# Alternating two heads' Gram products between the halves of TensorE's array

**Profiler page.** How to read it: one execution, slowest core, us unless ns; L and a number is a source line. 1 busy time by engine, 2 the same in 40 slices (tenths; PEclk the granted TensorE clock), 3 DMA queues, 4 the chain that set the end, 5 groups by cost and what they waited for, 6 DMA issues and landing times.

```text
span 2674.1 us, 35999 instructions
## 1 busy us (share of the span) xinstructions
PE 2428.9 (91%) x11788; PEld 1778.9 (67%) x11789; DVE 1027.1 (38%) x2941; ACT 581.7 (22%) x1794; POOL 361.2 (14%) x547
## 2 busy tenths in 40 slices
PE   5999999999999999999999999999999995899991
PEld 3777677776777677767776867686768673455550
DVE  1444435333533353335433543354335432111113
ACT  2213211221122112211231123112312231111110
POOL 1210022003200320032002200320022001000005
PEclk8979877998899889987998799879988997999996
DMA  8000000000000000000000000000000205511116
GB/s 300 1 16 1 9 16 2 16 10 16 6 12 9 16 9 9 9 16 1 17 9 16 1 17 1 25 1 17 1 25 1 101 4 181 175 59 55 63 55 208
DMA packets 33598, 100.61 MB, mean 38 GB/s; under 512 B 6365, under 2 KB 7005, under 8 KB 30782
## 3 DMA queue, kind: packets, MB, share of 16 engines
q1 hardware_dynamic: 23422, 62.15, 6.7%
q0 software_dynamic: 7712, 32.12, 3.6%
q10 hardware_dynamic: 2304, 4.20, 0.4%
HBM read 68.83 MB, written 29.62 MB: 37 GB/s over the span
## 4 chain that ended last, share of the span: by engine, by line
PE 79%; DVE 5%; issue 5%; POOL 4%; DMA 4%; ACT 2%; SPq 2%; DVEq 0%; POOLq 0%; ACTq 0%
PE ps L412 33%; PE ps L638 8%; PE ps L554 7%; PE ps L615 4%; PE ps L606 4%; PE ps L616 4%; DMA space<-routed_tokens 3%; PE ps L541 2%; PE ps L624 2%; PE ps L472 2%; PE ps L526 2%; POOL space L1332 2%; PE ps L527 1%; PE ps L542 1%; POOL space L1400 1%
## 5 line engine op out<-in xcount | busy, mean ns | idle before, releaser
L412 PE MATMUL ps<-space 128*128 128x256 f32 (+7 forms) x4720 | 1134.9, 381 | 41.4 <-issue 11.1
L412 PEld LDWEIGHTS ps<-space 128*128 128x128 f32 (+2 forms) x4720 | 778.0, 200 | 298.1 <-issue 150.9
L638 PE MATMUL ps<-space 128*128 128x512 f32 x512 | 260.7, 593 | 0.0
L1004 DVE COPY_PREDICATED space<-space,ps 128x256 f32<-128x256 uint8 x384 | 170.2, 443 | 202.9 <-PE ps L554 162.1
L554 PE MATMUL ps<-space 64*128 64x128 f32 x1536 | 242.4, 327 | 0.0
L554 PEld LDWEIGHTS ps<-space 64*128 64x128 f32 x1536 | 236.0, 241 | 0.0
L1074 DVE TENSOR_REDUCE space<-ps 128x1 f32<-128x256 f32 x256 | 108.7, 425 | 323.7 <-PE ps L617 323.7
L1297 POOL TENSOR_SCALAR space<-space 128x1 f32<-128x1 f32 (+1 forms) x80 | 16.2, 203 | 1423.5 <-DVE space L936 1087.0
L1068 DVE TENSOR_TENSOR space<-ps,space 128x256 f32<-128x256 f32 x256 | 108.6, 424 | 215.9 <-PE ps L606 215.9
L841 ACT COPY space<-ps 128x256 f32<-128x256 f32 x256 | 95.4, 373 | 440.9 <-PE ps L624 440.9
L615 PEld LDWEIGHTS ps<-space 128*128 128x128 f32 x512 | 94.7, 190 | 132.3 <-DVE space L1068 78.5
(11 more groups left out here) (168 smaller groups left out, 2314.9 us busy)
## 6 DMA issues: line engine op xcount, KB each, us to landing
space<-in_w_experts POOLq DMA_DIRECT2D x10, 1088.0 KB, 5.6
space<-routed_tokens SPq DMA_DIRECT2D x42, 256.0 KB, 2.7
routed_results<-space SPq DMA_DIRECT2D x40, 256.0 KB, 2.1
space<-in_w_experts SPq DMA_DIRECT2D x3, 2176.0 KB, 13.7
space<-in_xo SPq DMA_DIRECT2D x2, 2048.0 KB, 14.8
space<-in_x SPq DMA_DIRECT2D x8, 512.0 KB, 3.4
space<-in_ctxT SPq DMA_DIRECT2D x8, 512.0 KB, 3.4
x_scratch<-space SPq DMA_DIRECT2D x8, 512.0 KB, 2.7
```

The costliest lines, as they stand in the source:

```text
L412: last = mm(dst, a, b, start=(n == 0), stop=(n == len(pairs) - 1))
L638: mm(ps[:, 7, :], o_head[u % 2], wvo[:, h, :], start=(h == 0), stop=(h == XH - 1)).then_inc(s["out_mm"], 1)
L1004: nc.vector.copy_predicated(a, pick[:, n, :], ps[:, 2 + n // 2, (n % 2) * T:(n % 2 + 1) * T]).then_inc(s["near_picked" if n % 2 else "leve ...
```

**Old kernel.**

- time, median of 3 runs: 2666.18 us
- profiled execution, span: 2674.1 us
- TensorE (PE) busy: 2428.9 us, 91%
- VectorE (DVE) busy: 1027.1 us, 38%
- ScalarE (ACT) busy: 581.7 us, 22%
- GpSimd (POOL) busy: 361.2 us, 14%
- near Gram products, L554: 1536 instructions, 242.4 us busy
- picks, L1004: 384 instructions, 170.2 us busy
- mixing products of f = 0 to 3, L472: 256 instructions, 62.4 us busy
- chain that ended last, PE's share: 79%

**Computes.**

```python
z = tanh(xxx @ time_maa_w1).reshape(B, T, 5, 32)
mix = einsum('btfd,fdc->fbtc', z, time_maa_w2)       # the mixing products
...
w = exp(-exp(dd))                                     # the decays
def step(S, inputs):                                  # for each of 8 heads of 64 channels
    r_t, k_t, v_t, w_t = inputs
    kv = k_t[..., :, None] * v_t[..., None, :]
    out_t = einsum('bhn,bhnm->bhm', r_t, u[None, :, :, None] * kv + S)
    S = kv + w_t[..., :, None] * S
    return (S, out_t)
```

**Change tried.** The near products of a tile's two heads are issued in turn, head 0 on array rows 0 to 63 and head 1 on rows 64 to 127, into different banks. The diagonal is merged into level 0: the bonus multiplies r at even tokens and k at odd ones, so one product holds both terms, and a pick has five masks, not six. The order on TensorE and VectorE now goes by pairs of heads. The mixing products of f = 0 and 1 are issued in turn as well.

```diff
+            def mix_pair(i):
+                for k in range(KT):
+                    for f in range(2):
+                        rows = slice(DMIX * f, DMIX * (f + 1))
+                        last = mm(pair_of[f][:, k, :], w2[rows, 0, k * P:(k + 1) * P], z_a[rows], start=True, stop=True, tile_position=(DMIX * f, 0))
+                        if k == KT - 1:
+                            last.then_inc(s["mix_mm"], 1)
...
-                mix(i, 0)
-                mix(i, 1)
+                mix_pair(i)
...
+            def near_grams(i, k, b):
+
+                q = lev[(k + 1) % 2]
+                n = 2 * b + GROUPS * k
+                after(pe, "near_picked", i * (KT * GROUPS) + (n - 1 if n >= 2 else 0))
+                for level in range(2 * b, min(2 * b + 2, NEAR)):
                     for t in range(HALF):
                         o = slice(t * P, (t + 1) * P)
...
+                        for p in range(2):
+                            rows = slice(HS * p, HS * (p + 1))
+                            left, right = (ku[k % 2][rows, o], ru[k % 2][rows, o]) if level == 0 else (q[rows, level, o], q[rows, level, o])
+                            c = (level % 2) * T + t * P
+                            last = mm(ps[:, 2 + (n + p) % 3, c:c + P], left, right, start=True, stop=True, tile_position=(HS * p, 0))
+                            if t == HALF - 1 and level == min(2 * b + 1, NEAR - 1):
+                                last.then_inc(s["gram_near"], 1)
+
+            def pair_grams(i, k):
+                pe.wait_ge(s["k_decayed"], i * KT + k + 1)
+                pe.wait_ge(s["r_decayed"], i * KT + k + 1)
+                if k + 1 < KT:
+                    gaps(i, k + 1, [0])
+                far_gram(i, k, 0)
+                near_grams(i, k, 0)
+                if k >= 1:
+                    values(i, 2 * k - 2)
+                    values(i, 2 * k - 1)
+                far_gram(i, k, 1)
+                if k + 1 < KT:
+                    gaps(i, k + 1, [1])
+                near_grams(i, k, 1)
+                near_grams(i, k, 2)
...
-                for h in range(RH):
-                    if h // 2 + 1 < KT:
-                        gaps(i, h // 2 + 1, [h % 2])
-                    grams(i, h)
-                    if h >= 1:
-                        values(i, h - 1)
+                for k in range(KT):
+                    pair_grams(i, k)
+                values(i, RH - 2)
                 values(i, RH - 1)
...
+            def pick_pair(i, k, b):
+
+                n = i * (KT * GROUPS) + GROUPS * k + 2 * b
+                for p in range(2):
+                    a = a_near[p].rearrange("p t n -> p (t n)")
+                    if b == 0:
+                        wait_apart(dve, "far_copied", i * RH + 2 * k + p + 1)
                     else:
...
+                        wait_apart(dve, "near_picked", n + p - 1)
+                    wait_apart(dve, "gram_near", n + p + 1)
+                    nc.vector.copy_predicated(a, pick[:, 2 * b, :], ps[:, 2 + (2 * b + p) % 3, 0:T]
+                                              ).then_inc(s["near_picked" if 2 * b + 1 == NEAR else "level_picked"], 1)
+                if 2 * b + 1 == NEAR:
+                    return
+                for p in range(2):
+                    a = a_near[p].rearrange("p t n -> p (t n)")
+                    wait_apart(dve, "level_picked", (i * KT + k) * 4 + 2 * b + p + 1)
+                    nc.vector.copy_predicated(a, pick[:, 2 * b + 1, :], ps[:, 2 + (2 * b + p) % 3, T:2 * T]
+                                              ).then_inc(s["near_picked"], 1)
...
+                for k in range(KT):
+                    pick_pair(i, k, 0)
+                    if k >= 1:
+                        group_stats(i, k - 1)
+                    pick_pair(i, k, 1)
+                    if k + 1 < KT:
                         decay_queries(i, k + 1)
...
+                    pick_pair(i, k, 2)
+                    if k >= 1:
                         group_norm(i, k - 1)
...
+                nc.gpsimd.tensor_copy(k_to[:, :, 0], k_from[:, :, 0])
+                nc.gpsimd.tensor_scalar(k_to[:, :, 1], k_from[:, :, 1], bonus[:, k:k + 1], 1.0, ALU.mult, ALU.mult)
+                nc.gpsimd.tensor_scalar(r_to[:, :, 0], r_from[:, :, 0], bonus[:, k:k + 1], 1.0, ALU.mult, ALU.mult)
+                nc.gpsimd.tensor_copy(r_to[:, :, 1], r_from[:, :, 1]).then_inc(s["k_decayed"], 1)
```

More of the change, by code:

```diff
@@ L38 @@
 LEVELS = 8
+NEAR = 5
+GROUPS = 6
 XH, HD, ROT = 16, 128, 64
@@ L70, in constants @@
     gap[:, 1, 0, :] = -1.0 * (s < t)
-    pick = np.zeros((P, 6, HALF, P), np.int32)
-    pick[:, 0] = (s == t)[:, None, :]
-    for level in range(5):
+    pick = np.zeros((P, NEAR, HALF, P), np.int32)
+    for level in range(NEAR):
         h = 1 << level
         same = (s // (2 * h) == t // (2 * h)) & (s % (2 * h) < h) & (t % (2 * h) >= h)
-        pick[:, level + 1] = same[:, None, :]
+        pick[:, level] = (same | (s == t) if level == 0 else same)[:, None, :]
     half = ROT // 2
@@ L128, in program @@
         gap = tiles(HALF * 7 * P, HALF)
-        pick = ar.take(6 * HALF * P // 4).bitcast(U8).rearrange("p (l n) -> p l n", l=6)
+        pick = ar.take(NEAR * HALF * P // 4).bitcast(U8).rearrange("p (l n) -> p l n", l=NEAR)
         ident = ar.take(P)
@@ L166, in program @@
         mixed_x = [q.rearrange("p l n -> p (l n)")[:, 0:KT * T].rearrange("p (k n) -> p k n", k=KT) for q in lev]
-        ru = [ar.take(T) for _ in range(2)]
+        ru, ku = [ar.take(T) for _ in range(2)], [z_a, z_b]
         a_near = [tiles(HALF * P, HALF) for _ in range(2)]
@@ L200, in program @@
         ap.at = ctx_at
-        pick_wide = ap.take(6 * HALF * P).bitcast(I32)
+        pick_wide = ap.take(NEAR * HALF * P).bitcast(I32)
         def small(name, *shape, dt=F32):
@@ L234, in program @@
         low = Arena(space, projections_at)
-        low.at = HALF * 7 * P + 6 * HALF * P // 4
+        low.at = HALF * 7 * P + NEAR * HALF * P // 4
         assert low.take(P).shape == ident.shape
@@ L263, in program @@
         behind = (WORDS - am.at) // (HALF * C)
-        low.at = HALF * 7 * P + 6 * HALF * P // 4 + P
+        low.at = HALF * 7 * P + NEAR * HALF * P // 4 + P
         res = [(am if g < behind else low).take(HALF * C).rearrange("p (h n) -> p h n", h=HALF) for g in range(B)]
@@ L527, in gaps, with far_gram @@
                     mm(ps[:, 1, 0:3 * P], w, gap[:, h, 4 * P:7 * P], start=True, stop=True).then_inc(s["gap_mm"], 1)
-            def grams(i, h):
-                k, p = divmod(h, 2)
+            def far_gram(i, k, p):
                 rows = slice(HS * p, HS * (p + 1))
@@ L534, in grams @@
                 q = lev[(k + 1) % 2]
[L535 to L538, removed]
+                after(pe, "far_copied", i * RH + 2 * k + p)
                 for t in range(HALF):
@@ L544, in grams @@
                 mm(ps[:, 5, 3 * P:4 * P], q[rows, 0, 0:P], q[rows, 0, P:T], start=True, stop=True, tile_position=at).then_inc(s["gram_far"], 1)
-                for b in range(3):
-                    after(pe, "near_picked", i * (3 * RH) + (3 * h + b - 2 if h else 0))
+            def near_grams(i, k, b):
[3 more added lines that the diff above has]
+                for level in range(2 * b, min(2 * b + 2, NEAR)):
                     for t in range(HALF):
                         o = slice(t * P, (t + 1) * P)
[L550 to L556, removed]
+                        for p in range(2):
[20 more added lines that the diff above has]
+                near_grams(i, k, 2)
             def values(i, h):
@@ L565, in values @@
                     after(pe, "o_normed", i * KT + k - 1)
-                pe.wait_ge(s["near_picked"], i * (3 * RH) + 3 * (h + 1))
+                pe.wait_ge(s["near_picked"], i * (KT * GROUPS) + GROUPS * k + 5 + p)
                 v = [v_tok[:, t, h * HS:(h + 1) * HS] for t in range(HALF)]
@@ L796, in decays @@
                 if k >= 2:
-                    after(act, "gram_near", i * (3 * RH) + 6 * (k - 1))
+                    after(act, "gram_near", i * (KT * GROUPS) + GROUPS * (k - 1))
                 for h in halves:
@@ L991, in decay_queries @@
                 last.then_inc(s["r_decayed"], 1)
[L993 to L1001, removed]
-                    else:
-                        wait_apart(dve, "level_picked", (i * RH + h) * 3 + n // 2 + 1)
-                    nc.vector.copy_predicated(a, pick[:, n, :], ps[:, 2 + n // 2, (n % 2) * T:(n % 2 + 1) * T]
-                                              ).then_inc(s["near_picked" if n % 2 else "level_picked"], 1)
+            def pick_pair(i, k, b):
[4 more added lines that the diff above has]
+                        wait_apart(dve, "far_copied", i * RH + 2 * k + p + 1)
+                    else:
+                        wait_apart(dve, "near_picked", n + p - 1)
[9 more added lines that the diff above has]
+                                              ).then_inc(s["near_picked"], 1)
             def group_stats(i, k):
```

(17 more changed lines are left out.)

**After the run.** The kernel now needs 7.2% more time.

The changed kernel takes 2852.24 us as the median of 4 runs (2846.53 to 2860.68), the kernel before 2663.72 us beside it: a ratio of 1.072, 95% interval 1.0683 to 1.0758.

A forecast was written before the change was run, and what follows sets the result against it. TensorE was taken to set the pace of the Gram stage, with the new order closing a chain of waits across engines. Some 14 us lost a batch, 12.5 after low-clock relief, over 8 batches 100, gave 2768 us, range 2705 to 2850.

The forecast's parts named there:

- 14 us of loss a batch: Gram stage: longer middle pairs, less about 3 us each for the first and last pair, lose some 14 us a batch.
- the waits close a chain: Gram products of levels 2 and 3 wait through VectorE's picks, odd far copy and exponentials; 12.3 us to that point.
- a pair takes 17.8 us at full clock: Middle pair of the Gram stage: 12.3 us through two picks, then VectorE's work to decayed queries; 17.8 us, was 13.6.
- the low clock gives some back: Gram stage in low-clock stretches: the smaller near part cuts the loss to 12.5 us a batch, 100 over 8 batches.
- the range's upper end: 2850 us, the allowance for what added idle time does to the granted clock, which the rows do not tell.
- alternation may run two products at a time: Near products on the array's halves: the remaining 40 of a pair may take 2.4 us in place of 4.7.
- merging removes 0.95 us a pair: Near products: 8 of a pair's 48 instructions go, at 0.118 us each, 0.95 us.
- The mixing products at nothing: Alternated mixing products feed a busy VectorE, so their effect was put at nothing.

**Why the forecast had the direction right and the size wrong.**

The main cause is the order by pairs: it makes TensorE wait for other engines in a stage that TensorE had kept 99% busy. Its idle time rose from 245.2 to 450.0 us while its busy time fell by only 25.6, and 157.6 of the 179 us that the profiled span grew lie in the Gram stage; most of the rest, 20.4 us, is a new wait for GpSimd's keys ahead of a batch's first gap products. No other part carries the loss by itself: with the two heads' products not alternated in the same order the kernel took 2887.1 us, 35 more; the merged diagonal alone in the old order took 2674.3 us, a ratio of 1.0029 (0.9986 to 1.0072), and the alternated mixing products alone 2667.5, a ratio of 1.0006. Whether the merge's longer work on GpSimd adds to the waits of the new order was not tested.

The step that failed is TensorE's busy time, and the clock in it. The forecast held 14 us of loss a batch, 112 in all, over near products that cost 3.3 us less in each of 32 pairs, 106 in all; so it held 218 us of waits. For the low clock it took 12 us off the loss, as a smaller near part that is then worth 118. In the profiled runs the waits came to 204.8 us, near its 218. The busy time fell by 25.6 us and not by 118: the near products lost 79.6, and the gap and far products, unchanged in number, gained 53.5 at the lower granted clock. That the waits agree in sum is in part luck, since they were not all where the forecast had them.

- **That the waits close a chain: right.** The forecast named it before the run: the products of levels 2 and 3 wait for VectorE's second pick, that for the odd head's far copy, that for ScalarE's exponentials, and those for gap products issued directly before. The trace shows the wait, 2.89 us in a middle pair and 130.3 us in all ahead of the near products. With only the far copy moved ahead of the exponentials this idle time was 63.9 us and the kernel took 2794.1 us, 58 less. Not in the forecast were 1.3 to 1.6 us ahead of the third near group of every pair, 43 of the 130.3 us, which stayed.
- **That a pair takes 17.8 us at full clock: one link was missing.** The first half of that sum, 12.3 us from the start of the pair to the second near group, nearly held: in the kernel with unread matmuls in its waits it took 14.3 us in one pair, of which about 1.4 was the first gap products at half clock. The second half, 5.5 us from there to the next pair, was 7.5, part of it at half clock. I let VectorE's decayed queries end it. In fact GpSimd did: its keys for the next tile stand in its order behind group roots that wait for VectorE's statistics, and the new order had moved those statistics behind the waiting picks. With the keys put first as well, the kernel took 2771.6 us, 22.5 less again, but not by a shorter wait in sum: TensorE's idle time stayed (387.0 and 386.6 us), its busy time fell by 29.2, and the clock of the stage rose from 0.60 to 0.66. So the trace shows the link, and what it costs stays open.
- **That the low clock gives some back: wrong in sign.** The forecast reckoned with the clock of the kernel before, said that a smaller near part is worth more at half clock, and took the sum down from 14 to 12.5 us a batch for it. It left to the range's upper end what added idle time does to the granted clock, and this was the largest missed term: 53.5 us in the gap and far products alone. In the stage the clock fell from 0.75 on average to 0.61, with 1.2 and 2.4 GHz as its two levels. Gap and far products, unchanged in number, grew from 139.4 to 168.7 and from 155.5 to 179.7 us of busy time, and so ate most of the 79.6 us that the near products lost (242.4 to 162.8). With unread matmuls put in the waits the clock of the stage was 0.77 to 0.78 and the kernel took 2809.6 us, 43 less with no wait removed. The Trainium skill, "TensorE: Matmul & The Clock Gate", Part 1, says that a gate sets the array's clock by how busy the array has been recently; by that rule waits also slow the products between them, and this pair of runs agrees. The share of busy time does not tell the clock by itself: with the far copy moved TensorE was busy for 81% of the stage and not 73%, and the clock stayed at 0.60.
- **That alternation may run two products at a time: partly.** Sixteen near instructions with alternation took 1.16 us at full clock, 0.073 each; in the kernel before 24 took 2.84, 0.118 each. That is 1.6 times the rate, not twice; at half clock it is 1.7 (16 in 2.08 us, 24 in 5.32). "TensorEngine Tiling (Array Packing)" in the Trainium skill, Key Properties, says that different tiles of the array can load weights and multiply in parallel; the trace agrees. Its table of speedups has up to 2 for a dimension of 64 or less, which this case does not reach.
- **That merging removes 0.95 us a pair: it brought no gain of its own.** The near instructions fell from 242.4 to 208.0 us with the merge alone, but GpSimd's longer preparation raised the wait for its keys by 14.4 us, and the time did not move measurably.
- **The mixing products at nothing: right**, 2667.5 us with them alone.

The forecast missed 86 us of 188 (a sum of 100 us, given as 102). In the profiled runs the fall of the busy time fell short by 92 us, and the waits were 13 us shorter than the forecast held, which makes the 79 us by which the span grew beyond the forecast's 100. With the far copy and the keys both moved the kernel is still 4.6% slower than before (2771.6 us), with 63.8 us idle ahead of the near products and 52.4 ahead of the gap products; no run took these waits away.

**What to carry to other kernels.**

When work of two heads is put side by side on the engine that sets the pace, write down what each in-order queue does between a product and the reader that frees its bank: here one copy behind 1.1 us of exponentials cost 58 us. Split the forecast into waits and busy time, and hold each against the profile: here the waits came out near the forecast and the busy time did not. When a reordering helps, look which of the two fell: putting the keys first saved 22.5 us with the idle time unchanged. Count every engine of the loop, also one that is 14% busy. Price idle time on TensorE at more than its own length, since the products after it may run at the lower clock: 43 us of this kernel's 188 came back when the waits were filled with work of no use.

**What the runs showed of the hardware that I had not expected.**

- The granted clock of the stage was lower with TensorE 73% busy (518 of 706 us, clock 0.61) than with it 99% busy (544 of 548 us, clock 0.75), and rose to 0.77 to 0.78 with useless matmuls in the gaps. With the far copy moved TensorE was 81% busy (538 of 660 us) and the clock 0.60; with the keys moved as well it was again 81% busy (500 of 620 us) and the clock 0.66. Full occupation does not hold the upper level either: one batch of the kernel before ran at 0.60 with TensorE busy for the whole stretch of 81.8 us. What sets it there stays open.
- A head's block of eight near instructions followed by the other head's takes 1.61 us for 16, 0.10 each, and not the 0.118 of the kernel before, even with no alternation inside the blocks.
- In the changed kernel VectorE's seven query multiplications took 1.50 us where GpSimd was idle (from 1013.21 us), and 2.95 us where GpSimd multiplied keys (from 1033.13). The Trainium skill, "SBUF — State Buffer", SBUF: two separate sides, says that GpSimd and VectorE instructions with two inputs in SBUF contend for one port pair; the two durations agree with that, and no run here tests it by itself.
